# An eight-stage transformer kernel: dummy products moved to the first stage, the first transfers reordered, and other orders on ACT and DVE

## The chip, the cores and the metric

The program runs on all 8 cores of one Trainium2 chip, two dies of four cores. The cores exchange nothing: each computes 128 of the 1024 rows of the input (4 batches of 256 rows, two cores for a batch). The metric is the device time of the slowest core in microseconds (us). Before the change the median of three runs is 231.49 us (230.23 to 231.65).

## The reference

Eight residual steps `x = x + f(layernorm(x))`, in float32, on x of 4 x 256 x 256:

```
x = x + _L0_xattn_ref(_layernorm(x), ctx_512, ...)   # sim = (x kv) kv^T over the width, normalised, softmax
x = x + _L0_ffn_ref(_layernorm(x), ...)              # router, 16 experts of 176, top 4, and a shared expert of 704
x = x + _L1_xattn_ref(_layernorm(x), ctx_512, ...)   # 16 heads, latent queries and keys, rotary tables
x = x + _L1_ffn_ref(_layernorm(x), ...)              # weights to -1, 0, 1; activations to 8 bits; 256 -> 1024 -> 256
x = x + _L2_xattn_ref(ctx_512, _layernorm(x), ...)   # adjacency from the context: the 76 largest of 256 kept
x = x + _L2_ffn_ref(_layernorm(x), ...)              # 8 experts of 16, top 2
x = x + _L3_xattn_ref(_layernorm(x), ctx_512, ...)   # 16 heads, no rotary on the queries
x = x + _L3_ffn_ref(_layernorm(x), ...)              # router, 16 experts of 176, top 4, and a shared expert of 704
```

The quantizations are `xq = clip(round(x / s), -128, 127)` with `s = max|x| / 127 + 1e-5` of the row, and the same for the hidden row.

## The kernel before

Each engine has its instructions written out by hand, in one stream, with semaphores between the engines; no planner sets an order. What stands ahead of an instruction in its engine's stream has to be done, or at least issued, before it. All transfers are issued by SyncE (SP) in one order, and a transfer into a ring slot waits for that slot's readers.

The stages on TensorE (PE) are `l0_attention`, `ffn(0)`, `attention(0)`, `quantized` (with `adjacency`), `small_experts`, `attention(1)`, `ffn(1)`; DVE and ACT have functions of the same names, and GpSimd (POOL) does the powers for the norms and part of the splitting of weights.

**ffn.** The 3520 hidden columns are 7 groups of 512. For a group the gate and up matrices (`ringGU`, 1024 KB, 4 slots) and the down matrix (`ringD`, 512 KB, 4 slots) are loaded. Six of the seven groups are split: ACT makes a high part of the gate and the up matrix (`high`, L1156, two casts), DVE and POOL the low parts (L909, L1368, L1359), and PE does 12 products (L548) from these. One group is whole (L526, 4 products in float32). A PE iteration g is: gate and up of g, a fusion step if the table `FUSE_FFN` has one, transposes of g-1 (L558), down of g-2 (L566). An ACT iteration is: Silu of g, the copy of the fusion step, `high` of group g+2, the copy of the transposed hidden part g-1 (L1231).

**fusion steps.** The weights of the attentions are multiplied with each other ahead of their use (`fuse`, from `rawB` and `rawA`). Of the eight steps of the first attention two run at the end of `l0_attention` (L444, L455), four in ffn(0), two later.

**router.** DVE finds the four largest of 16 probabilities, from `pr` in SBUF (L855 to L877).

**attention.** Eight pairs of heads, in a software pipeline over t: PE does scores (L647), queries, transposes (L659), weighted sums (L669), output (L677); DVE the largest of a row (L982) and the division (L990); ACT multiplies the largest with the norm's factor (L1274), does the exponentials (L1277) and copies (L1265, L1285, L1292). In attention(0) DVE also quantizes the weights of the next stage in steps (L955, L957, L959), placed by `QUANT_AT`. In attention(1) the score banks are doubled, and ACT also casts weights for ffn(1) (L1156).

**quantized.** DVE scales, clips and rounds in three operations each for the activations (L1036, L1038, L1040) and the hidden row (L1071, L1073, L1075); between them it forms the adjacency sum (L1051 to L1056).

**dummy products.** `keep_clock(n)` issues n/2 products of 128x256 from `keys` whose result nobody reads (L427): 2 ahead of attention(0)'s transposes, 2 in `small_experts`, 2 in each of the first three iterations of attention(1), and 2 ahead of ffn(1)'s transposes.

## Time and profile before

| | |
|---|---|
| median of three runs | 231.49 us |
| the profiled execution's own time | 230.95 us |
| its span (slowest core, core 1) | 229.1 us |
| spans of the eight cores | 224.7 to 229.1 us |
| PE, DVE, ACT, POOL busy | 198.6, 133.3, 119.1, 54.8 us |
| DMA, page of the profile, first 97 us | 0.9 or more of the 16 engines busy in nearly every slice |
| PEclk, page of the profile | 9 (0.9 or more) in all slices but four between 131 and 155 us (7, 9, 6, 5) |

Times within the execution count from the span's start. A matrix product in float32 appears as two records, so "x12" products of the split kind are 12 records and "x8" of L526 are 4 products. The execution's time is 1.85 us above the span of its slowest core. The chain of waits follows the work that ended last back from the end; the timeline gives each instruction with the idle time before it and what released it.

### The profile page before, as it was taken

To read this page: it belongs to the slowest core of one execution; us is meant where nothing else is said; L and a number is where in the kernel's file an instruction comes from. 1 tells how busy PE (TensorE), PEld (TensorE's weight loads), DVE (VectorE), ACT (ScalarE), POOL (GpSimd) and SP (SyncE) were. 2 spreads that over 40 slices of the span, in tenths; PEclk is the share of its full clock that TensorE was granted. 3 is DMA by queue.
4 is the path that set the end of the run, shared out by engine and by line. 5 is a ranking of instruction groups with operands and counts; after the bars stand their busy time and mean duration, and the time that the engine had idled before them with its cause. 6 is when DMAs were issued, how large, how long until landed. Compare 5 with 4: busy or idle time off the path is not lost.

```text
span 229.1 us, 4496 instructions; the slowest of 8 cores (224.7 to 229.1 us)
## 1 busy us (share of the span) xinstructions
PE 198.6 (87%) x1293; PEld 143.0 (62%) x1293; DVE 133.3 (58%) x383; ACT 119.1 (52%) x271; POOL 54.8 (24%) x42
## 2 busy tenths in 40 slices
PE   0987979999999989999886856988879789899995
PEld 0654447787878768777554635736646447488884
DVE  2351799878442548798557846311756536967720
ACT  2144649674243746854566536435896516546220
POOL 1001478585000000000001001009080001937400
PEclk9999999999999999999999979659999999999999
DMA  5999999999999999995850450000505000072300
GB/s 96 294 305 334 336 318 364 334 343 329 341 336 327 338 325 332 267 225 119 240 184 4 142 226 3 0 0 0 183 6 184 3 0 0 0 277 93 92 0 23
DMA packets 8615, 41.94 MB, mean 183 GB/s; under 512 B 1104, under 2 KB 1936, under 8 KB 6416
## 3 DMA queue, kind: packets, MB, share of 16 engines
q1 hardware_dynamic: 8592, 41.66, 56.6%
q8 instruction: 11, 0.18, 0.3%
q14 instruction: 12, 0.10, 0.1%
HBM read 41.53 MB, written 0.13 MB: 182 GB/s over the span
## 4 chain that ended last, share of the span: by engine, by line
PE 52%; DVE 14%; DMA 11%; ACT 9%; issue 8%; SPq 4%; DVEq 1%; POOL 1%; ACTq 0%; POOLq 0%
PE banks L566 11%; DMA ringGU<-in_w 11%; PE banks L548 10%; PE banks L604 3%; ACT WORK L1277 3%; PE banks L558 3%; PE banks L647 3%; PE banks L677 2%; PE banks L669 2%; PE banks L455 2%; PE banks L659 2%; DVE WORK L982 2%; PE banks L616 2%; PE banks L427 2%; PE banks L635 2%
## 5 line engine op out<-in xcount | busy, mean ns | idle before, releaser
L548 PE MATMUL banks<-WGr,XTr 128*128 128x512 f32 x144 | 37.9, 411 | 1.2 <-POOL WGr L1359 1.1
L548 PEld LDWEIGHTS banks<-WGr,XTr 128*128 128x128 f32 x144 | 26.8, 188 | 8.4 <-issue 2.6
L1359 POOL TENSOR_TENSOR WGr<-ringGU,WGr 128x1024 fp32r<-128x1024 f32 x12 | 29.4, 2448 | 3.4 <-ACT WGr L1156 3.4
L1156 ACT CAST WGr<-ringGU 128x1024 fp32r<-128x1024 f32 x24 | 24.6, 1048 | 9.5 <-PE banks L548 5.0
L566 PE MATMUL banks<-ringD,WORK 128*128 128x256 f32 x112 | 26.2, 379 | 0.0
L1377 POOL TENSOR_TENSOR rstd<-vare,minus_half 128x1 f32<-128x1 f32 x9 | 5.2, 583 | 80.8 <-ACT twork L1125 53.4
L566 PEld LDWEIGHTS banks<-ringD,WORK 128*128 128x128 f32 x112 | 20.3, 190 | 2.3
L1368 POOL TENSOR_TENSOR WGr<-ringGU,WGr 128x512 fp32r<-128x512 f32 x12 | 17.3, 1444 | 14.9 <-ACT WGr L1156 10.2
L982 DVE TENSOR_REDUCE WORK<-banks 128x2 f32<-128x512 f32 x16 | 11.1, 692 | 14.6 <-PE banks L647 13.1
L1277 ACT ACTIVATE WORK<-banks,WORK,rstd 128x256 f32<-128x256 f32 x32 | 17.9, 562 | 1.5
L923 DVE SCALAR_TENSOR_TENSOR WORK<-banks,score,WORK 128x176 f32<-128x176 f32 (+12 forms) x46 | 14.5, 373 | 5.3 <-PE banks L548 3.7
L990 DVE TENSOR_SCALAR WORK<-WORK 128x256 f32<-128x256 f32 x32 | 12.8, 400 | 3.4
L909 DVE TENSOR_TENSOR WGr<-ringGU,WGr 128x512 fp32r<-128x512 f32 x10 | 13.3, 1330 | 2.3 <-ACT WGr L1156 2.3
L647 PE MATMUL banks<-keys,queries 64*128 64x256 f32 x64 | 11.2, 425 | 3.7 <-ACT queries L1265 3.7
L1377 POOL TENSOR_TENSOR small<-vare,plus_half 128x1 f32<-128x1 f32 x1 | 0.5, 547 | 53.3 <-DVE vare L799 53.3
L659 PE MATMUL banks<-ident,WORK 128*128 128x128 f32 x64 | 10.1, 280 | 3.0 <-ACT WORK L1285 2.3
L1231 ACT COPY WORK<-banks 128x512 f32<-128x512 f32 x14 | 8.2, 584 | 8.4 <-PE banks L558 8.3
L1274 ACT ACTIVATE WORK<-WORK,rstd 128x2 f32<-128x2 f32 x16 | 4.8, 299 | 13.6 <-DVE WORK L982 10.1
L677 PE MATMUL banks<-PF,WORK 128*128 128x256 f32 x32 | 11.1, 429 | 0.1
L455 PE MATMUL banks<-rawB 128*64 128x256 f32 x64 | 10.0, 437 | 1.0 <-ACT rotated L1134 1.0
L1285 ACT COPY WORK<-banks 128x512 f32<-128x512 f32 x16 | 9.4, 587 | 2.4 <-PE banks L659 2.3
L659 PEld LDWEIGHTS banks<-ident,WORK 128*128 128x128 f32 x64 | 7.0, 141 | 5.8 <-issue 5.7
(231 smaller groups left out, 366.4 us busy)
## 6 DMA issues: line engine op xcount, KB each, us to landing
ringGU<-in_w SPq DMA_DIRECT2D x14, 1024.0 KB, 9.0
ringD<-in_w SPq DMA_DIRECT2D x14, 512.0 KB, 13.3
rawB<-in_B SPq DMA_DIRECT2D x4, 960.0 KB, 23.6
rawB<-in_B SPq DMA_DIRECT2D x4, 896.0 KB, 12.4
rawA<-in_A SPq DMA_DIRECT2D x4, 896.0 KB, 12.8
ringGU<-in_w1ffn SPq DMA_DIRECT2D x3, 1024.0 KB, 16.0
rawA<-in_Wq SPq DMA_DIRECT2D x4, 512.0 KB, 11.3
rawA<-in_Kq SPq DMA_DIRECT2D x4, 384.0 KB, 13.0
```

The lines of the kernel that those rows point to most:

```text
L455: last = mm(bank[(q % 2) * C:(q % 2 + 1) * C, (q // 2) * D:(q // 2 + 1) * D], rKv[:, g, q, :], rWo[:, g, q, :], start=True, stop=True)
L548: last = mm(bank[:, :], XTr[:, x, k, :], WGr[:, m % 2, y, w, k * GW:(k + 1) * GW], start=(k == 0 and x + y == 0), stop=(k == KD - 1 and x ...
L566: last = mm(PB[6][:, 0:D], HT[:, n % 2, q * P:(q + 1) * P], ringD[:, ring_slot(f, g), q * D:(q + 1) * D], start=(g == 0 and q == 0), stop= ...
L647: last = mm(score_banks(l, t)[:, e, :], Q2[own, n % 2, :], keys[own, :], start=True, stop=True)
L659: last = tr(PB[7][:, (k * 2 + e) * P:(k * 2 + e + 1) * P], expw(l, t)[:, e, k * P:(k + 1) * P], ident[:, :])
L677: mm(PB[6][:, 0:D], CCT[:, n % 2, :], PF[:, t, :], start=(t == 0), stop=(t == PAIRS - 1)).then_inc(sem("y_done"), 1)
L923: last = v.scalar_tensor_tensor(hid[:, n % 2, lo:hi], PB[2 + n % 2][:, lo:hi], score[:, e:e + 1], sil[:, n % 2, lo:hi], ALU.mult, ALU.mult)
L982: v.tensor_reduce(nmx[:, n % 2, :], score_banks(l, t), AX.X, ALU.max, negate=True)\
L1156: sc.copy(WGr[:, m % 2, 0, w, :], ringGU[:, ring_slot(f, g), w * KD * GW:(w + 1) * KD * GW]).then_inc(sem(("gate_high", "up_high")[w]), 1)
L1277: sc.activation(expw(l, t)[:, e, :], score_banks(l, t)[:, e, :], ACT.Exp, bias=nmr[:, n % 2, e:e + 1], scale=rstd[:, 0:1], accum_out=esum[ ...
L1359: g_.tensor_tensor(WGr[:, m % 2, 1, 1, :], ringGU[:, ring_slot(f, g), o:2 * o], WGr[:, m % 2, 0, 1, :].bitcast(F32), ALU.subtract)\
L1368: g_.tensor_tensor(WGr[:, m % 2, 1, 0, GW:2 * GW], ringGU[:, ring_slot(f, g), GW:2 * GW], WGr[:, m % 2, 0, 0, GW:2 * GW].bitcast(F32), ALU ...
```

## The change

- `WARM_START`: 6, 1, 1, 1, 5 and 1 dummy products at six places of the first stage and the start of ffn(0), from a tile of ones that DVE sets first. All other dummy counts become 0.
- SP issues the first attention's weights (`rawB`) later, and the rotary tables and `identb` much later, than ffn(0)'s groups.
- The fusion steps of the first attention: none in `l0_attention`, one in each of ffn(0)'s iterations 1 to 6.
- ACT casts the second group's gate matrix after the copy of the transposed rows, not before.
- The router's probabilities (`odds`, `chosen`) lie in PSUM; the first round of the neighbours reads `SIM` itself, without a copy.
- attention(0): the last step of the second weight matrix (L959) moves behind the loop; the last query copy stands ahead of the last but one exponentials.
- quantized: two operations in place of three in both roundings; the adjacency sum stands behind the hidden row's rounding.
- attention(1): the product of largest and norm factor moves from ACT to DVE; the fusion's last copy and the cast `high(1, 0, 1)` move behind the first query copy and the first exponentials; `high(1, 1, ..)` is done at t = 4 and t = 6, not twice at t = 4.

SP's stream from the first group on, before and then now (`ringGU` and `ringD` are the groups, `rawB` the fusion weights, `mixing` the router's):

```order
L342 DMA ringGU<-in_w 128x2048
L312 DMA rawB<-in_B 128x1792
L306 DMA mixing<-in_mixing 128x596
L342 DMA ringGU<-in_w 128x2048
L348 DMA ringD<-in_w 128x1024
L342 DMA ringGU<-in_w 128x2048
L348 DMA ringD<-in_w 128x1024
L312 DMA rawB<-in_B 128x1792
L348 DMA ringD<-in_w 128x1024
L306 DMA identb<-in_identb 128x128
L342 DMA ringGU<-in_w 128x2048
```

```order
L344 DMA ringGU<-in_w 128x2048
L308 DMA mixing<-in_mixing 128x596
L344 DMA ringGU<-in_w 128x2048
L350 DMA ringD<-in_w 128x1024
L344 DMA ringGU<-in_w 128x2048
L314 DMA rawB<-in_B 128x1792
L350 DMA ringD<-in_w 128x1024
L344 DMA ringGU<-in_w 128x2048
```

The fourth group's matrices stand ahead of one `rawB` where they stood behind two, of two down matrices where they stood behind three, and of `identb`.

PE's stream from the end of the first stage into ffn(0), before and then now (L444 and L455 are fusion steps, now L446 and L457; L420, now L422, the transposes of the centred rows):

```order
L500 MATMUL banks<-WORK 128x256 x2
L444 MATMUL banks<-rawB 96x64 x8
L455 MATMUL banks<-rawB 64x256 x4
L420 MATMUL banks<-ident,XN 128x128 x2
L513 MATMUL banks<-mixing,XT 128x17 x2
L526 MATMUL banks<-ringGU,XT 128x512 x4
L548 MATMUL banks<-WGr,XTr 128x512 x12
L558 MATMUL banks<-ident,WORK 128x128 x4
```

```order
L507 MATMUL banks<-WORK 128x256 x2
L429 MATMUL banks<-AXsum 128x256 x5
L422 MATMUL banks<-ident,XN 128x128 x2
L429 MATMUL banks<-AXsum 128x256
L522 MATMUL banks<-mixing,XT 128x17 x2
L535 MATMUL banks<-ringGU,XT 128x512 x4
L557 MATMUL banks<-WGr,XTr 128x512 x12
L446 MATMUL banks<-rawB 96x64 x8
L567 MATMUL banks<-ident,WORK 128x128 x4
```

Five dummy products stand where the two fusion steps stood, and the first fusion step stands behind the second group's products.

ACT's stream at the start of attention(1), before and then now (L1265, now L1276, is the query copy; L1277, now L1289, the exponentials):

```order
L1145 COPY MFT<-banks 128x512
L1125 ACTIVATE twork,vare<-XN 128x257
L1147 COPY MF<-banks 128x2x256
L1156 CAST WGr<-ringGU 128x1024
L1265 COPY queries<-banks 128x128 x2
L1274 ACTIVATE WORK<-WORK,rstd 128x2
L1277 ACTIVATE WORK<-banks,WORK,rstd 128x256 x2
L1265 COPY queries<-banks 128x128
L1274 ACTIVATE WORK<-WORK,rstd 128x2
```

```order
L1159 COPY MFT<-banks 128x512
L1139 ACTIVATE twork,vare<-XN 128x257
L1276 COPY queries<-banks 128x128
L1161 COPY MF<-banks 128x2x256
L1276 COPY queries<-banks 128x128
L1289 ACTIVATE WORK<-banks,WORK,rstd 128x256 x2
L1170 CAST WGr<-ringGU 128x1024
L1276 COPY queries<-banks 128x128
```

The first query copy stands ahead of the fusion copy and the cast behind the first exponentials; the small product L1274 is gone from ACT.

```diff
-WARM_ATTENTION_NORM = (4, 0)
-WARM_EXPERTS_HIDDEN = 4
-WARM_FIRST_PAIRS = 4
-WARM_FFN_NORM = 4
+WARM_START = (12, 2, 2, 2, 10, 2)
+WARM_ATTENTION_NORM = (0, 0)
+WARM_EXPERTS_HIDDEN = 0
+WARM_FIRST_PAIRS = 0
+WARM_EXPERTS_NORM = (0, 0)
+WARM_FFN_NORM = 0
 SUMS_AT = (2, 4, 6)
-QUANT_AT = ((3, 4, 5), (6, 7, 8))
-SPLIT_AT = 4
+QUANT_AT = ((3, 4, 5), (6, 7))
+SPLIT_AT = (4, 6)
...
-        pk = sb("pk", [P, E])
+        odds, chosen = banks[:, 6, 320:320 + EX], banks[:, 6, 352:352 + E]
...
-        FUSE_FIRST, FUSE_FFN, FUSE_FILL = range(2), {2: range(2, 3), 3: range(3, 4), 4: range(4, 5), 5: range(5, 6)}, range(6, 8)
+        FUSE_FFN, FUSE_FILL = {g: range(g - 1, g) for g in range(1, NG)}, range(6, 8)
...
             def l0_attention():
+                pe.wait_ge(sem("warm_set"), 1)
+                keep_clock(WARM_START[0], PB[7], AX_)
                 pe.wait_ge(sem("ident_loaded"), 16)
...
                 last.then_inc(sem("sim_done"), 1)
-                fuse(0, FUSE_FIRST)
+                keep_clock(WARM_START[4], PB[7], AX_)
...
+                left = twork
                 if r == 0:
                     dve.wait_ge(sem("sim_copied"), 1)
-                    for t in range(LT):
-                        picked(v.tensor_copy(twork[:, t, :], SIM[:, t, :]))
+                    left = SIM
...
-                    v.tensor_reduce(nmx[:, n % 2, :], score_banks(l, t), AX.X, ALU.max, negate=True)\
-                        .then_inc(sem("max_done"), 1)
+                    most = v.tensor_reduce(nmx[:, n % 2, :], score_banks(l, t), AX.X, ALU.max, negate=True)
+                    if l == 1:
+                        link(most)
+                        if t == 0:
+                            dve.wait_ge(sem("rstd_ready"), norms[0])
+                        most = v.tensor_scalar(nmr[:, n % 2, :], nmx[:, n % 2, :], rstd[:, 0:1], None, ALU.mult)
+                    most.then_inc(sem("max_done"), 1)
...
                 if l == 0:
+                    weights_quantized(WQ_ORDER[1], 2)
                     for step in range(2):
                         weights_quantized(WQ_ORDER[2], step)
...
                 for half in halves:
-                    picked(v.tensor_scalar(hq2[:, half], hq[:, half], hr, -128.0, ALU.mult, ALU.max))
-                for half in halves:
-                    picked(v.tensor_scalar(hq2[:, half], hq2[:, half], 127.0, RNE, ALU.min, ALU.add))
-                for half in halves:
-                    v.tensor_scalar(hqb[:, half], hq2[:, half], RNE, None, ALU.subtract).then_inc(sem("q_quant"), 1)
-                    dve.wait_ge(sem("picked"), taken)
+                    picked(v.tensor_scalar(hq2[:, half], hq[:, half], hr, RNE, ALU.mult, ALU.add))
+                for c, half in enumerate(halves):
+                    dve.wait_ge(sem("picked"), taken + c)
+                    v.tensor_scalar(hqb[:, half], hq2[:, half], RNE + 127.0, RNE, ALU.min, ALU.subtract).then_inc(sem("q_quant"), 1)
...
-                fuse(0, FUSE_FIRST)
-                high(0, 1, 0)
 
             def ffn(f, stage):
                 squares(stage)
                 act.wait_ge(sem("centred_copied"), CENTRED.index(stage) + 1)
                 sc.copy(XTr[:, 0, :, :], XT[:, :, :]).then_inc(sem("xt_high"), 1)
+                if f == 0:
+                    high(0, 1, 0)
...
                 for t in range(PAIRS + 5 + l):
                     if l == 1 and 0 <= t - 1 < PAIRS:
                         query_copied(t - 1)
+                    if l == 0 and t == PAIRS:
+                        query_copied(t - 1)
+                    if l == 1 and t == 1:
+                        fuse(1, FUSE_LAST)
                     if 0 <= t - 2 < PAIRS:
                         exps(t - 2)
+                    if l == 1 and t == 2:
+                        high(1, 0, 1)
```

## Rows read from the trace of the kernel before

**Rows 1.** Cores: span and mean granted TensorE clock
```profile
core 1: 229.1 us, clock 0.970
core 3: 224.7 us, clock 0.992
```

**Rows 2.** Chain of waits: start us, us, what
```profile
9.83 24.20 DMA ringGU<-in_w
...
57.35 2.81 PE banks L548 x12
...
60.59 1.73 PE banks L566 x8
```

**Rows 3.** Timeline, 15 to 30 us: start, us, engine line [idle <-releaser]; then L526's min/median/max ns
```profile
15.72 0.48 DVE L811 TENSOR_SCALAR XN<-X,small 128x128 f32<-128x128 f32 x2
17.71 1.97 PE L455 MATMUL banks<-rawB 128*64 128x256 f32 x8 [1.00 <-ACT rotated L1134]
21.83 5.42 PE L526 MATMUL banks<-ringGU,XT 128*128 128x512 f32 x8
26.60 2.37 POOL L1359 TENSOR_TENSOR WGr<-ringGU,WGr 128x1024 fp32r<-128x1024 f32 x1 [2.97 <-ACT WGr L1156]
26.75 2.26 DVE L870 TENSOR_TENSOR pk<-pr,rest 128x16 f32<-128x16 f32 x1
...
L526 PE MATMUL banks<-ringGU,XT x16: 592/592/1201, 21.8 to 199.6; 128*128 128x512 f32 x16
```

**Rows 4.** Last group's transfer in ffn(0): its issue, and KB, us to landing
```profile
39.70 0.33 SPq L342 DMA_DIRECT2D ringGU<-in_w  x1
...
ringGU<-in_w SPq DMA_DIRECT2D x1, 1024.0 KB, 9.7
```

**Rows 5.** Timeline, attention(0), last pair
```profile
111.38 0.70 PE L647 MATMUL banks<-keys,queries 64*128 64x256 f32 x4 [0.93 <-ACT queries L1265]
...
111.62 1.22 DVE L959 TENSOR_SCALAR ringGU<-ringGU 128x2048 bf16<-128x2048 f32 x1
...
113.08 0.69 DVE L982 TENSOR_REDUCE WORK<-banks 128x2 f32<-128x512 f32 x1 [0.24 <-DVE ringGU L959]
```

**Rows 6.** Timeline, the quantized stage
```profile
123.93 0.42 DVE L1038 TENSOR_SCALAR WORK<-WORK 128x128 f32<-128x128 f32 x2
...
126.80 0.69 ACT L1323 ACTIVATE WORK<-banks,small 128x512 f32<-128x512 f32 x1 [1.08 <-PE banks L740]
...
128.51 0.75 DVE L1060 SCALAR_TENSOR_TENSOR WORK<-banks,small,WORK 128x512 f32<-128x512 f32 x1 [0.18 <-ACT WORK L1323]
...
133.41 0.75 DVE L1073 TENSOR_SCALAR WORK<-WORK 128x512 f32<-128x512 f32 x2
...
134.65 1.01 PE L749 MATMUL banks<-identb,WORK 128*128 128x128 bf16 x8 [2.27 <-DVE WORK L1075]
...
136.06 1.87 PE L756 MATMUL banks<-WBdown,WORK 128*128 128x256 bf16 x8 [0.40 <-ACT WORK L1327]
```

**Rows 7.** Timeline, small experts; then the PE window's busy us, granted clock, DMA
```profile
147.33 0.35 DVE L1102 SCALAR_TENSOR_TENSOR a<-a,small,score 128x128 f32<-128x128 f32 x1
...
148.01 2.07 PE L427 MATMUL banks<-keys 128*128 128x256 f32 x4
...
145.00:155.00 10.00, 9.28 (x37) 0.50 0.00 0
```

**Rows 8.** Timeline, attention(1)
```profile
156.09 1.05 ACT L1156 CAST WGr<-ringGU 128x1024 fp32r<-128x1024 f32 x1
...
159.21 0.30 ACT L1274 ACTIVATE WORK<-WORK,rstd 128x2 f32<-128x2 f32 x1
...
168.04 0.70 PE L647 MATMUL banks<-keys,queries 64*128 64x256 f32 x4 [1.10 <-ACT queries L1265]
...
171.53 0.70 PE L647 MATMUL banks<-keys,queries 64*128 64x256 f32 x4
...
174.46 0.70 PE L647 MATMUL banks<-keys,queries 64*128 64x256 f32 x4
```

More of the change, by code:

```diff
@@ L364, in _ @@
             gate_up_group(0, 2)
+            b_weights(0, 0)
             down_group(0, 1)
+            gate_up_group(0, 3)
+            down_group(0, 2)
+            gate_up_group(0, 4)
             b_weights(0, 1)
-            down_group(0, 2)
-            load(identb[:, :].bitcast(U16), "identb", "late_loaded")
-            gate_up_group(0, 3)
+            down_group(0, 3)
+            gate_up_group(0, 5)
+            down_group(0, 4)
+            b_weights(0, 2)
+            gate_up_group(0, 6)
+            down_group(0, 5)
+            a_weights(0, 0)
+            b_weights(0, 3)
+            down_group(0, 6)
             for dst, name in ((cosq[:, :, :], "cosq"), (sinq[:, :, :], "sinq")):
                 load(dst, name, "rope_loaded")
-            gate_up_group(0, 4)
-            down_group(0, 3)
-            b_weights(0, 2)
-            gate_up_group(0, 5)
-            down_group(0, 4)
-            gate_up_group(0, 6)
-            a_weights(0, 0)
-            down_group(0, 5)
-            b_weights(0, 3)
-            down_group(0, 6)
             a_weights(0, 1)
@@ L387, in _ @@
             quantized_weights(WQ_ORDER[2])
+            load(identb[:, :].bitcast(U16), "identb", "late_loaded")
             for g in range(NHG):
@@ L421, in centred_transposes, with keep_clock @@
                 last.then_inc(sem("centred_T"), 1)
-            def keep_clock(count, bank=PB[0]):
+            def keep_clock(count, bank=PB[0], source=keys):
                 for _ in range(count // 2):
-                    mm(bank[:, 0:S], keys[:, 0:P], keys[:, :], start=True, stop=True)
+                    mm(bank[:, 0:S], source[:, 0:P], source[:, :], start=True, stop=True)
             def fuse(l, some):
@@ L1189, in ffn @@
                 sc.copy(XTr[:, 0, :, :], XT[:, :, :]).then_inc(sem("xt_high"), 1)
+                if f == 0:
+                    high(0, 1, 0)
                 act.wait_ge(sem("logits_max"), f + 1)
                 act.wait_ge(sem("rstd_ready"), 3 if f == 0 else 9)
-                sc.activation(pr[:, 0:E], PB[6][:, 0:E], ACT.Exp, bias=nmax, scale=rstd[:, 0:1], accum_out=rsum)
-                sc.activation(pr[:, E:EX], PB[6][:, E:EX], ACT.Exp, scale=minus_rstd).then_inc(sem("logits_exp"), 1)
+                sc.activation(odds[:, 0:E], PB[6][:, 0:E], ACT.Exp, bias=nmax, scale=rstd[:, 0:1], accum_out=rsum)
+                sc.activation(odds[:, E:EX], PB[6][:, E:EX], ACT.Exp, scale=minus_rstd).then_inc(sem("logits_exp"), 1)
                 if f == 0:
@@ L1248, in attention @@
                     fuse(0, FUSE_FILL[:1])
-                else:
-                    fuse(1, FUSE_LAST)
-                    high(1, 0, 1)
                 base = l * PAIRS
@@ L1273, in exps @@
                         act.wait_ge(sem("rstd_ready"), 4 if l == 0 else 8)
-                    sc.activation(nmr[:, n % 2, :], nmx[:, n % 2, :], ACT.Copy, scale=rstd[:, 0:1]).then_inc(sem("bias_ready"), 1)
-                    act.wait_ge(sem("bias_ready"), n + 1)
+                    if l == 0:
+                        sc.activation(nmr[:, n % 2, :], nmx[:, n % 2, :], ACT.Copy, scale=rstd[:, 0:1]).then_inc(sem("bias_ready"), 1)
+                        act.wait_ge(sem("bias_ready"), n + 1)
                     for e in range(2):
@@ L1313, in attention @@
                         fuse(1, FUSE_DRAIN)
-                    if l == 1 and t == SPLIT_AT:
-                        gate_up_high(1, 1)
+                    if l == 1 and t in SPLIT_AT:
+                        high(1, 1, SPLIT_AT.index(t))
             def quantized():
```

54 lines of the change are left out of this document (29 added, 25 removed).

## Prediction

> **What bounds the kernel now.** The cores come first. They do the same work, yet their spans run from 224.7 to 229.1 us, and the slowest has the lowest mean granted clock [rows 1]. So part of the time is a matter of where each core's TensorE falls to half clock. The profiled execution took 230.95 us, 1.85 above its span and 0.54 below the median of 231.49.
>
> The chain of waits then shows which stage hangs on what. To 34.0 us it is one transfer: the fourth group's matrices, issued at 9.83, landed 24.2 us later because every byte queued ahead of them had to pass [rows 2]. From there to 66 us PE is busy without a gap, in a pattern of 2.81 us of split products, a fusion step of about 1 us, 0.4 of transposes and 1.73 of down products for each group [rows 2]. The page shows the DMA engines full until 97 us, so a faster PE in ffn(0) soon meets the transfers again. In attention(0) and in the quantized stage the chain lies on DVE [rows 5, 6], in the small experts on PE at half clock [rows 7], in attention(1) on ACT until the fifth pair and on PE after it [rows 8]. ffn(1) is PE's, and the change takes nothing from its products.
>
> **First stage and ffn(0).** The centred rows are written by 16.2 us, but PE is in the two fusion steps, the second of which ends at 19.7, and the first group's products start at 21.83 [rows 3]. Those products took 5.42 us, with records of up to 1201 ns against a median of 592 [rows 3]: most of them ran at the lower level, 1.2 GHz, and 4 products at 2.4 GHz would take 3.45. The change removes both: 19.7 - 16.2 = 3.5 us of fusion steps (one moves to the second iteration, where PE waits for POOL anyway) and about 2 us of slow products. The earlier small products of the stage gain perhaps 1 us more when PE is already warm. PE alone would be 5.5 to 6.5 us ahead at the fourth group. The twelve dummy records ahead of the first transposes cost nothing if the clock rises while they run; at half clock throughout, where four records took 2.07 [rows 7], they last 6.2 us from about 1.6 on and delay the transposes, which started at 6.05, by up to 1.8 us; the transfer-bound end of ffn(0) would take that up.
>
> That lead does not survive. Until the last group's matrices, 13,802 KB are transferred now (7 gate and up pairs of 1024, 5 down parts of 512, 3 rawB of 896, mixing 298, the first inputs 864, identb and tables 224); they landed at 39.70 + 9.7 = 49.4 us [rows 4]. Only the last 224 KB move behind, at 13,802 / 48.3 us worth 0.8 us: 48.6. From there ACT's two casts take 2.0 (at 1.05 each [rows 8]), the copy of the hidden part waits behind them, 0.6, then transposes and down of the group before, 0.4 + 1.7 and 0.2 of handovers, the split products 2.8, the sixth fusion step, which is new here, 1.0, transposes and down, 0.4 + 1.7: 59.5. Now that point is 60.59 + 1.73 = 62.3 [rows 2]. **-2.8 us.** Bounds: -1.0 if the transfers come a little later than in order, -6.0 if they do not bind.
>
> The probabilities in PSUM: L870, on 16 columns, took 2.26 us beside a POOL operation that ran from 26.60 to 28.97 and ended together with it [rows 3]. This goes, but gate_low and the high cast behind it are the later ones, so I cost it at 0 (-0.5 at best). The Trainium skill, SBUF — State Buffer, "Who interferes with whom", says that a VectorE instruction with both inputs in SBUF and a GpSimd instruction that reads SBUF exclude each other for their whole length, while one SBUF input does not contend. By that rule the 2.26 us fall to some 0.2, and the trace agrees with the first half. The removed copies of SIM are DVE time with slack behind it.
>
> **attention(0).** The last pair's maximum started at 113.08, directly behind L959 (1.22 us), while its scores had ended at 112.1 [rows 5]. Without L959, and with the query copy ahead of the exponentials (it was the releaser of these scores), it starts at about 111.9: 1.2 us. Behind it two fusion copies on ACT stay where they are, so I take **-0.9** (bounds 0 and -1.2). L959 and the two steps after it, 3.7 us, then run from about 115 to 118.7 and are covered by the last pair's way through PE, which ends after 119; without that cover they would cost their excess. The dummies ahead of the norm lay in PE's wait for DVE: 0.
>
> **quantized.** One operation of each rounding goes: 0.42 [rows 6], of which 0.4 is on the chain, and 0.75, of which 0.7. The four adjacency operations stood between 127.06 and 128.3, and the hidden product started at 128.51, though the Silu it needs had ended at 127.49 [rows 6]; it can start at 127.6: 0.9. They now lie in DVE's wait for the down products, and the down products wait for the first two of them; by my count they are done 0.2 us before. **-2.0** (bounds -1.2 and -3.0). The lower bound holds a further 0.8: PE idled 2.27 us ahead of L749, and L756 ran in 1.87 us at half clock, so 0.9 at full [rows 6]. With 1.4 us less idle the fall may not come.
>
> **small experts.** Two dummies ran from 148.01 to 150.08, while their follower's input was ready at 147.7: 2.0 us on the chain, because PE was at 0.50 for ten microseconds [rows 7]. At full clock they take half and end with the input. Which core is slowest varies, so **-0.5** (bounds 0 and -2.0).
>
> **attention(1).** ACT's cast of 1.05 us stood ahead of the first query copy [rows 8]; the scores come 0.9 earlier. The small product costs ACT 0.30 and a wait of 0.1 for each pair [rows 8]: 1.6 over four pairs. The pair of casts ahead of the fifth pair's scores (168.04, with ACT as releaser) is halved: 1.0. Against it, the first cast returns as a piece of 1.05 behind the first exponentials. 0.9 + 1.6 + 1.0 - 1.05 = 2.4. After that the period is PE's own, 174.46 - 171.53 = 2.93 us without a gap [rows 8], and nothing more is won; the new DVE operation (0.2 and a wait) lies in DVE's slack. The six dummies lay beside ACT. **-2.4** (bounds -1.0 and -3.5).
>
> **ffn(1).** The dummies ahead of it lay in a wait for DVE; the router reads PSUM in place of SBUF in a dozen small operations on the chain, between -0.3 and +0.3: 0.
>
> **Sum.** -2.8 - 0.9 - 2.0 - 0.5 - 2.4 = -8.6, so 222.35 for an execution like the profiled one, and **222.9** for the median. With the terms near their ends together, 218.5 to 226.
>
> **Rivals.**
> *TensorE stays slow.* For: the slowest core was at 0.50 for ten microseconds [rows 7], and the change drops dummies inside that stretch and behind it. The Trainium skill, TensorE: Matmul & The Clock Gate, "What's actually happening", says that half clock is the default and activity releases it; by that rule fewer products late mean more time at 1.2 GHz, which speaks against this change. The row agrees on the two levels. Against: behind that stretch PE is at full level again in the first pairs. Ten microseconds more at half clock cost about 4, the difference between the extreme cores [rows 1]: 226.9. Chance 0.15.
> *Slower than before.* The same mechanism, held through attention(1): a pair there is 2.93 us of PE work and would take about 5.4. Four pairs eat the whole gain (4 x 2.5 = 10); eight give 222.9 + 20 = 243, and even five give 235. It decides at the fourth cold pair. Against: even the slowest core's mean granted clock is 0.970 over the whole span [rows 1], so no fall lasted that long. Chance 0.04.
> *Transfers do not bind.* If the fusion weights behind the groups free more than I count, ffn(0) gives -6: 219.7. For: 1440 KB less stand ahead of the fourth group. Chance 0.13.
> *The gains lie beside the path.* ffn(0) gives 1.0, attention(1) 1.0: -5.4, 226.1. Chance 0.12.
> *The change does not do what it says.* The first dummies do not raise the clock: ffn(0) is slower at its start, but transfer-bound at its end, costing 1: 223.9. Chance 0.05. All terms cancel to within 1%: 0.02.
>
> **How the numbers follow.** The forecast has 0.49. Range 218.5 to 227: it leaves out the slower case, the null case and the outer parts of the first two rivals, together under 0.2. About 1% (2.3 us) is what a measurement can tell from no change. Faster by over 1%: all cases but two, 0.94. Same 0.02. Slower 0.04.
>
> **What would show it.** Records of L535 near 592 ns from the first one; its start near 16 us; the last group's cast starting when its transfer lands, near 48.6; the end of ffn(0) 2.8 us earlier; the maximum of the last pair right behind its scores; a shorter idle time ahead of the hidden row's transposes; the fifth scores of attention(1) near 2.4 us nearer to its start, and 2.93 us from there. A granted clock of 0.50 over more than 4 us after 155 us would make the first rival right, a PE wait for a fusion transfer in ffn(0) would make the first term wrong.

## The result and the profile after

The changed kernel took **243.36 us** (median of four runs, 241.85 to 244.85) against 231.42 for the kernel before: a ratio of 1.059, 95% interval 1.052 to 1.065. The forecast was 222.9 and its range ended at 227. In two of the four runs all eight cores, in the others four and six of them, had a mean granted clock of TensorE of 0.83 to 0.86, so the two medians compare kernels under different clocks; that the clock is the cause and not a disturbance beside it is what the experiments had to show.

Cores of the profiled run (span, mean granted clock), which took 244.63 us:

```profile
core 0: 240.7 us, clock 0.849
...
core 3: 242.3 us, clock 0.833
...
core 4: 238.0 us, clock 0.853
```

Before, the slowest core had 229.1 us and 0.970 [rows 1]. The page of the slowest core shows where the clock goes (PEclk in tenths, 40 slices), and how the chain of waits has moved to PE, which had 52% of it before:

```profile
PEclk9999888888877888888888888555579799999999
...
PE 70%; DMA 9%; DVE 7%; issue 5%; ACT 3%; SPq 3%; POOL 1%; DVEq 0%; ACTq 0%; POOLq 0%
```

The windows give it to the microsecond (us, then busy time of PE, PEld, DVE, ACT and POOL, the granted clock, DMA share, GB/s). Core 3:

```profile
20.00:21.00 1.00, 1.00 (x4) 0.50 (x3) 0.76 (x7) 0.98 (x3) 0.16 (x1) 1.00 1.08 310
21.00:22.00 1.00, 1.00 (x6) 0.81 (x5) 0.62 (x4) 1.00 (x1) 0.88 (x1) 0.95 0.95 308
22.00:23.00 1.00, 0.52 (x2) 0.04 (x1) 0.00 (x0) 0.99 (x4) 1.00 (x1) 0.81 0.93 320
181.00:182.00 1.00, 1.00 (x6) 0.45 (x5) 0.21 (x2) 1.00 (x4) 0.00 (x0) 0.81 0.03 8
182.00:183.00 1.00, 1.00 (x8) 0.84 (x8) 0.74 (x2) 0.94 (x2) 0.12 (x1) 0.97 0.00 0
```

and core 0:

```profile
70.00:71.00 1.00, 1.00 (x10) 0.90 (x9) 0.00 (x0) 0.59 (x1) 0.00 (x0) 1.00 1.08 325
71.00:72.00 1.00, 1.00 (x10) 1.00 (x9) 0.68 (x2) 0.00 (x0) 0.00 (x0) 0.83 1.01 306
230.00:231.00 1.00, 1.00 (x6) 0.82 (x5) 0.00 (x0) 0.23 (x1) 0.00 (x0) 0.90 0.00 0
231.00:232.00 1.00, 1.00 (x7) 0.78 (x6) 0.43 (x1) 0.46 (x1) 0.00 (x0) 1.00 0.00 0
```

A granted clock of **0.81** begins within a microsecond at full load and ends within a microsecond at full load, about 160 us later in both cases (21.7 to 182.1, and 71.1 to 230.5). It is neither 1.0 nor the 0.50 of [rows 7], and the trace of the kernel before has it nowhere. Cores 2 to 7 have it from 21.5 to 22.3 us on, cores 0 and 1 from about 71. So on six of the eight cores it begins before any place is reached at which the change took dummy products away. In the other runs it takes or spares cores 0 and 1, 2 and 3, 4 and 5, 6 and 7 together, and the cores of a spared pair have spans of 221 to 228 us, against 224.7 to 229.1 before (the two ends in [rows 1]): a gain was there, under a clock that took it back. The Trainium skill, TensorE: Matmul & The Clock Gate, "Seeing it yourself", knows this level: a limiter of the peak current that sets 13/16 of full clock, for a whole die, while the load lasts. The level agrees with the rows; the extent (pairs of cores, not dies) and the end (after 160 us, with the load unchanged) do not.

What the state costs here: on the chip called D below, cores of the kernel before had a median span of 226.1 us without it and 241.6 with it, cores of the changed kernel 222.6 and 238.6. So some 16 us in either kernel, and core for core the change is 3 to 3.5 us faster in either state.

### The profile page after: what moved, and what is told of

Its sections match the earlier page's. It is cut to its first block, busy times and chain, and to the rows that moved or that the text cites. A ratio compares the mean times of both kernels' runs of the same rounds, so it can differ in the third digit from the quotient of the medians.

```text
span 242.3 us, 4499 instructions; the slowest of 8 cores (238.0 to 242.3 us)
## 1 busy us (share of the span) xinstructions
PE 220.6 (91%) x1299; PEld 159.3 (66%) x1299; DVE 133.2 (55%) x386; ACT 118.3 (49%) x263; POOL 55.4 (23%) x42
## 4 chain that ended last, share of the span: by engine, by line
PE 70%; DMA 9%; DVE 7%; issue 5%; ACT 3%; SPq 3%; POOL 1%; DVEq 0%; ACTq 0%; POOLq 0%
PE banks L575 11%; PE banks L557 10%; DMA ringGU<-in_w 9%; PE banks L656 6%; PE banks L613 4%; PE banks L686 4%; PE banks L668 4%; PE banks L678 4%; PE banks L625 4%; PE banks L639 4%; PE banks L567 3%; PE banks L457 3%; PE banks L644 3%; PE banks L535 1%; PE banks L468 1%
## 5 line engine op out<-in xcount | busy, mean ns | idle before, releaser
L557 PE MATMUL banks<-WGr,XTr 128*128 128x512 f32 x144 | 40.0, 430 | 1.2 <-POOL WGr L1377 1.1
L557 PEld LDWEIGHTS banks<-WGr,XTr 128*128 128x128 f32 x144 | 28.8, 202 | 8.4 <-issue 2.5
L575 PE MATMUL banks<-ringD,WORK 128*128 128x256 f32 x112 | 28.8, 408 | 0.0
L575 PEld LDWEIGHTS banks<-ringD,WORK 128*128 128x128 f32 x112 | 22.1, 206 | 2.9
L1386 POOL TENSOR_TENSOR WGr<-ringGU,WGr 128x512 fp32r<-128x512 f32 x12 | 18.9, 1573 | 21.9 <-ACT WGr L1170 17.1
L1289 ACT ACTIVATE WORK<-banks,WORK,rstd 128x256 f32<-128x256 f32 x32 | 17.9, 563 | 9.5 <-DVE WORK L998 8.8
L656 PE MATMUL banks<-keys,queries 64*128 64x256 f32 x64 | 14.7, 543 | 2.4 <-ACT queries L1276 2.4
L668 PE MATMUL banks<-ident,WORK 128*128 128x128 f32 x64 | 12.2, 323 | 3.1 <-ACT WORK L1297 3.0
L678 PE MATMUL banks<-WORK,values 128*64 128x128 f32 x128 | 12.2, 319 | 0.0
L1245 ACT COPY WORK<-banks 128x512 f32<-128x512 f32 x14 | 8.2, 584 | 7.9 <-PE banks L567 7.7
L429 PE MATMUL banks<-AXsum 128*128 128x256 f32 x30 | 10.4, 492 | 1.6 <-DVE AXsum L1119 1.6
L567 PE MATMUL banks<-ident,WORK 128*128 128x128 f32 x56 | 9.4, 295 | 2.2 <-ACT WORK L1245 1.5
## 6 DMA issues: line engine op xcount, KB each, us to landing
rawA<-in_A SPq DMA_DIRECT2D x4, 896.0 KB, 13.3
```

The costliest lines, as they stand in the source:

```text
L557: last = mm(bank[:, :], XTr[:, x, k, :], WGr[:, m % 2, y, w, k * GW:(k + 1) * GW], start=(k == 0 and x + y == 0), stop=(k == KD - 1 and x ...
L567: last = tr(PB[4][:, q * P:(q + 1) * P], hid[:, n % 2, q * P:(q + 1) * P], ident[:, :])
L575: last = mm(PB[6][:, 0:D], HT[:, n % 2, q * P:(q + 1) * P], ringD[:, ring_slot(f, g), q * D:(q + 1) * D], start=(g == 0 and q == 0), stop= ...
L656: last = mm(score_banks(l, t)[:, e, :], Q2[own, n % 2, :], keys[own, :], start=True, stop=True)
L668: last = tr(PB[7][:, (k * 2 + e) * P:(k * 2 + e + 1) * P], expw(l, t)[:, e, k * P:(k + 1) * P], ident[:, :])
L678: last = mm(PB[5][e * C:(e + 1) * C, 0:P], values[:, k, :], PT[:, n % 2, k, e, :], start=(k == 0), stop=(k == LT - 1))
```

## The experiments

"Pairs" counts pairs of cores whose mean granted clock was under 0.90, out of four for each run. The count sees long stretches at 0.81 only; one that begins late does not bring the mean under 0.90. Pairs of one run are not independent of each other. The kernels of a group ran on one chip, together with the kernel before; the chips are called A to E. Each chip was measured at one time only, so what is said of a chip below may belong to that hour.

| kernel | start dummies | late dummies | chip | pairs | median us |
|---|---|---|---|---|---|
| changed (first measurement) | all | none | not recorded | 13 of 16 | 243.36 |
| e1_no_start_dummies | none | none | A | 5 of 24 | 239.63 |
| e4_first_block_alone | first 6 | none | A | 16 of 24 | 240.52 |
| e5_no_start_late_kept | none | all | A | 0 of 16 | 225.71 |
| e2_start_dummies_alone, orders of before | 14 of 15 | all | A | 0 of 36 | 231.31 |
| before | none | all | A | 1 of 48 | 230.59 |
| e3_start_and_late | all | all | B | 0 of 20 | 225.36 |
| e6_attention_pair_missing | none | all but attention(0) | B | 2 of 16 | 232.70 |
| e7_attention_pair_alone | none | attention(0) | B | 2 of 24 | 228.01 |
| e8_zero_source | all, of zeros | none | B | 12 of 24 | 243.51 |
| before | none | all | B | 0 of 28 | 230.27 |
| e9, e10, e11, e12 | all | ffn(1); attention(0); middle; none | C | 0 of 96 | 226.94, 228.06, 228.07, 228.57 |
| before | none | all | C | 0 of 48 | 230.24 |
| e13_changed_third | all | none | D | 11 of 32 | 241.53 |
| e14_dummies_only, orders of before | 14 of 15 | none | D | 18 of 28 | 247.76 |
| e15_late_removed_only, orders of before | none | none | D | 20 of 32 | 247.64 |
| e16_start_and_late_again | all | all | D | 5 of 24 | 236.93 |
| before | none | all | D | 9 of 44 | 243.27 |
| e17, orders of before | none | all but attention(0) | E | 19 of 24 | 244.60 |
| e18, orders of before | none | attention(0) | E | 0 of 24 | 233.87 |
| before | none | all | E | 3 of 44 | 231.65 |

**First group: is it the start dummies?** The 0.81 began some 20 us in, so my first theory was that dense work from 1.6 us on sets it off.

```diff
-WARM_START = (12, 2, 2, 2, 10, 2)
+WARM_START = (0, 0, 0, 0, 0, 0)        # e1
+WARM_START = (12, 0, 0, 0, 0, 0)       # e4
```

> The changed kernel with its 15 first-stage dummy products taken out; nothing put back. Theory (start dummies set it off): warm products on all eight cores from 1.6 us on bring the granted clock of 0.81 about 16 us later. Without them no core shows 0.81, mean clocks are near 0.97, and the time is 223 to 227 us: the forecast 222.9, plus what a half clock in the first products costs again (up to 2), plus half clock where the late dummies are missing. First rival (a denser ffn(0) sets it off: new order of transfers, moved fusion steps): 0.81 comes on most cores in ffn(0) all the same, mean clocks 0.83 to 0.86, time 241 to 245. Second rival (the missing late dummies): 0.81 again, 241 to 245.

> The changed kernel with the first 6 dummy products kept (the ones ahead of all work) and the other 9 of the first stage taken out. If the early rise of the clock is what counts, it is as the changed kernel: 0.81 on most cores, 240 to 245 us. If the sum of dense work between 7 and 22 us counts, no core or some cores reach 0.81: 223 to 235. Rival of the denser ffn(0): 241 to 245 as with any count.

e1 still had the 0.81 in four of six runs, in its trace from 75 us on; its two runs without took 226.7 and 227.4. e4 had it in every run.

e2 is the kernel before with the start dummies added, e5 the changed kernel with `WARM_START` zero and the four late constants back at `(4, 0)`, 4, 4 and 4.

> The kernel before with the dummy products of the first stage added (6, 1, 1, 1 and 5, from the tile of ones; the sixth place is left empty), all else as before, the late dummies too. Theory (start dummies set it off): 0.81 on most cores from about 22 us on, mean clocks 0.83 to 0.86; the kernel before is near 229 to 231 us and 0.81 cost the changed kernel about 20, so 245 to 252. First rival (the denser ffn(0)): no 0.81, clocks 0.97 to 0.99, 229 to 232 us.

> The changed kernel without the first-stage dummies and with the late ones of the kernel before put back; so the transfer order and the ACT and DVE orders alone. Theory (start dummies set it off): no 0.81, 222 to 226 us, at or below the kernel without any dummies by up to 3 us, since the late dummies keep the clock up around 150 us. First rival (denser ffn(0)): 241 to 245.

**The first theory falls**: e2 never shows 0.81, and runs as the kernel before (ratio 1.004, 1.000 to 1.008). e5 has none either, and at 225.71 us it is faster than both kernels (0.973, 0.963 to 0.982). What the kernels without 0.81 share is their late dummies. Where these are gone, the first six dummies do go with more of it on this chip: 16 of 24 pairs in e4, 5 of 24 in e1.

**Second group: which of the late ones, and do the ones ahead of them matter with it?**

```diff
+WARM_ATTENTION_NORM = (4, 0)           # e3: and EXPERTS_HIDDEN, FIRST_PAIRS, FFN_NORM = 4, start dummies kept
+WARM_ATTENTION_NORM = (0, 0)           # e6: e5 without this one place
+WARM_ATTENTION_NORM = (4, 0)           # e7: e1 with this one place
-            v.memset(AX_[:, :], 1.0)   # e8: the changed kernel, dummies from zeros
+            v.memset(AX_[:, :], 0.0)
```

> The changed kernel with all late dummy products of the kernel before put back beside the 15 of the first stage. So far a fall to 0.81 took whole pairs of cores (0 and 1, 2 and 3, ...), at about 21 or at 71 to 76 us. Theory (two triggers, each a burst of dense products with nothing ahead of it to soften the step: start dummies plus the new ffn(0) start give the fall at 21 us, the missing two dummies ahead of attention(0) the one at 71): the 21 us falls stay, those at 71 go; several pairs at 0.83 to 0.86, 238 to 243 us. Rival (the late dummies of the kernel prevent it altogether, by whatever way): no 0.81, clocks 0.97 to 1.00, 222 to 227 us.

> The kernel that was fastest so far (no dummies in the first stage, all late ones kept: 225.7 us) without the two dummy products ahead of attention(0). Theory (their absence opens the trigger at 71 us): about one pair of cores in five falls to 0.81 after 71 us, so about half of the executions take 237 to 241 us and the others 222 to 227. Rival (the other late dummies, near 150 us, matter): no 0.81 here, 222 to 227 in all executions.

> The changed kernel with no dummies but the two products ahead of attention(0). Theory (these two close the trigger at 71 us): no core at 0.81, some at 0.50 near 150 us, 224 to 228 us. Rival (the late ones near 150 us matter): as with no dummies at all, one pair in five at 0.81 and half of the executions at 237 to 247 us.

> The changed kernel with its dummy products made from a tile of zeros in place of ones; the dummies give PE the same work in time. If what counts is that PE is already at full clock and busy when ffn(0) begins, nothing changes: two to four pairs at 0.81, 240 to 245 us. If the switching of the array in the dummies themselves counts, the falls at 21 us become rarer, those at 71 us stay as with no dummies: half of the executions at 222 to 227.

The late dummies again kept the clock at full (e3, 0 of 20, 0.979 with 0.970 to 0.988), although the first 21 us of e3 are those of the changed kernel. Without the place ahead of attention(0) two of four runs fell (e6). With it alone one run of six fell by the count of the table, but e7's trace holds something that I had not expected: on core 1 the 0.81 begins at 190.3 and on core 0 at 190.5, and neither is in the count, since their means were 0.939 and 0.955. On core 1 that is some 10.5 us after the other place where dummies had stood, ahead of ffn(1). PE had idled 1.09 us there, dropped to 0.50 and come back to full. Its timeline:

```profile
179.77 0.49 PE L422 MATMUL banks<-ident,XN 128*128 128x128 f32 x2 [1.09 <-DVE XN L822]
```

and the windows of the same core (columns as above):

```profile
184.00:187.00 3.00, 3.00 (x12) 2.38 (x11) 1.92 (x9) 2.23 (x3) 1.07 (x1) 0.79 0.00 0
188.00:191.00 3.00, 3.00 (x13) 1.96 (x12) 3.00 (x3) 2.87 (x4) 3.00 (x2) 0.96 0.00 0
194.00:200.00 6.00, 6.00 (x27) 5.04 (x27) 2.66 (x7) 2.73 (x4) 0.95 (x1) 0.81 0.69 241
```

With zeros in place of ones the 0.81 still comes (e8, 12 of 24, from just under 22 us on in its trace), so it does not need the ones. The changed kernel with ones did not run on this chip, so whether zeros make it rarer is not shown.

**Third group: one late place at a time, and the changed kernel unaltered as control.**

```diff
+WARM_FFN_NORM = 4                                  # e9
+WARM_ATTENTION_NORM = (4, 0)                       # e10
+WARM_EXPERTS_HIDDEN = 4; WARM_FIRST_PAIRS = 4      # e11
```

> The changed kernel with one late place filled again: the two dummy products ahead of ffn(1)'s transposes. So far every kernel with all late dummies kept its clock (0 of 72 pairs of cores at 0.81 in three kernels, start dummies or not), though their first 21 us equal those of kernels in which half of the pairs fell there. Theory A (one late place decides, this one: without it PE falls to half clock near 180 us and steps back to full in the dense ffn(1)): no 0.81, 222 to 228 us. Theory B (it is the place ahead of attention(0)): as changed, 2 to 4 pairs of 4 at 0.81, 238 to 245 us. Theory C (the more releases from half to full clock in an execution, the more falls to 0.81, wherever they are): fewer pairs than in the changed kernel, 1 to 2 of 4, median still 236 to 242.

> The changed kernel with one late place filled again: the two dummy products ahead of attention(0). Theory A (the place ahead of ffn(1) decides): as changed, 2 to 4 pairs of 4 at 0.81, 238 to 245 us. Theory B (this place decides): none, 222 to 228. Theory C (the number of releases): as with theory A less one pair at most.

> The changed kernel with the dummies in the small experts and in the first three pairs of attention(1) put back, the places ahead of attention(0) and ffn(1) left empty. Theories A and B: 0.81 as changed, 238 to 245 us. Theory C (the number of releases; these places hold one or two of the three or four falls to 0.50): clearly fewer pairs, 0 to 1 of 4, and a median of 224 to 240. Theory D (these products decide alone): none, 222 to 227.

> The changed kernel once more, unaltered, on the same chip as its three variants, since the kernels so far ran on different chips. If the falls to 0.81 belong to the kernel: 241 to 245 us, 2 to 4 pairs of cores at 0.81 in each execution (13 of 16 before). If they belonged to the chip of the first measurement: 223 to 227.

The control decided more than the variants: **on chip C the unaltered change took 228.57 us and was faster than before** (0.988, 0.982 to 0.994), without any 0.81. The state belongs to the chip (or the hour) as well as to the kernel, and this group could tell nothing on its cause. It did give a clean trace of the change, used below.

**Fourth group: the parts of the dummy change alone, beside the change.**

> The changed kernel, unaltered, as the control on this chip. If this chip shows the 0.81 state as the first did: 241 to 245 us, 2 to 4 pairs of cores of 4 at 0.81. If it is like the last chip: 225 to 229 us and no core at 0.81, and then the three kernels beside it can only show their times at full and half clock.

> The kernel before with its late dummy products removed and those of the first stage added (without the sixth place): the dummy part of the change alone. If the dummies make the 0.81 state: as many pairs as in the changed kernel beside it, 245 to 252 us. If it needs the new orders too: none, and 232 to 236 us, slower than before by the half clock around 150 us (in the last call the missing late dummies cost about 2 to 3).

> The kernel before with its late dummy products removed and nothing added. If their absence is what opens the 0.81 state: about one pair in five at 0.81, half of the executions at 243 to 250 us. If the state needs the first-stage dummies: none, 231 to 235 us.

> The changed kernel with all late dummies put back, the first-stage ones kept (225.4 us before, 0 of 20 pairs at 0.81). If the late dummies prevent the state on any chip: 224 to 228 us again beside a changed kernel at 241 to 245. If it was chance: pairs at 0.81 here as in the changed kernel.

Chip D shows the state in the kernel before too, in 9 of 44 pairs. With nothing changed but the late dummies gone (e15) it was 20 of 32 and every run; adding the start dummies to that (e14) made no more, 18 of 28. The changed kernel with late dummies put back had 5 of 24, as few as before. So the late dummies do not prevent it on such a chip. In the orders of before, their absence makes it about three times as frequent; in the changed kernel the step is smaller, 11 of 32 pairs against 5 of 24, which so few runs hardly tell apart. The changed kernel was not slower than the one before here: 241.53 against 243.27 us. In every trace of this group that has it, the 0.81 begins between 74 and 77 us.

**Fifth group: the one place.** Both are the kernel before but for this:

```diff
-WARM_ATTENTION_NORM = (4, 0)
+WARM_ATTENTION_NORM = (0, 0)           # e17, all other late ones kept
-WARM_EXPERTS_HIDDEN = 4                # e18, the same for FIRST_PAIRS and FFN_NORM
+WARM_EXPERTS_HIDDEN = 0
```

> The kernel before without the two dummy products ahead of attention(0), the other late ones kept. Theory (the idle stretch there, 1.1 us in place of 0.2, and the full load behind it set the fall to 0.81 off, on a chip that shows it): more than half of the pairs of cores at 0.81 with an onset near 71 us, nearly every execution at 242 to 246 us. Rival (the number of releases from half clock later on counts): as the kernel before beside it. On a chip without the state: 229 to 232 us.

> The kernel before with only the two dummy products ahead of attention(0); those of the small experts, of attention(1) and ahead of ffn(1) are gone. Theory (the place ahead of attention(0) decides): no more pairs at 0.81 than in the kernel before beside it; undisturbed executions at 231 to 235 us, since half clock costs more around 150 us. Rival (the number of releases): about as with all late dummies missing, more than half of the pairs at 0.81, 246 to 249 us. On a chip without the state: 231 to 235 us.

**19 of 24 pairs against none, on one chip.** Two products of 1.03 us in all, taken from PE's wait for DVE, made the kernel before 6% slower (1.063, 1.056 to 1.069). Timeline of PE on core 0 of e17:

```profile
63.08 3.62 PE L566 MATMUL banks<-ringD,WORK 128*128 128x256 f32 x16
67.79 0.50 PE L420 MATMUL banks<-ident,XN 128*128 128x128 f32 x2 [1.09 <-DVE XN L811]
68.32 0.90 PE L444 MATMUL banks<-rawB 64*96 64x64 f32 x16
```

The windows of that core before and after the fall (columns as above):

```profile
68.00:72.00 4.00, 3.96 (x42) 3.22 (x41) 0.42 (x1) 1.67 (x5) 0.55 (x1) 1.00 1.03 351
74.00:78.00 4.00, 3.68 (x35) 3.23 (x33) 1.96 (x4) 1.86 (x5) 0.00 (x0) 0.81 1.00 332
```

All eight cores of this trace fell between 72 and 74 us. The same timeline in e18, where the two products fill the wait and 0.23 us of idle time is left:

```profile
63.41 3.62 PE L566 MATMUL banks<-ringD,WORK 128*128 128x256 f32 x16
66.87 1.03 PE L427 MATMUL banks<-keys 128*128 128x256 f32 x4
68.12 0.49 PE L420 MATMUL banks<-ident,XN 128*128 128x128 f32 x2 [0.23 <-DVE XN L811]
```

and its window, at full clock:

```profile
74.00:78.00 4.00, 3.49 (x39) 3.13 (x39) 2.27 (x4) 2.25 (x5) 0.00 (x0) 1.00 1.04 344
```

Since e18 lacks the other late dummies, it pays in half clock: 233.87 us, ratio 1.012 (1.007 to 1.017).

## Where the forecast held and where it failed

The unaltered change on chip C (e12, profiled at 226.34 us, slowest core 1 with 224.6) can be set against the sum term by term. The marks are the starts of the operations that write X; core 1 of e12 as an example:

```profile
L954 DVE SCALAR_TENSOR_TENSOR X<-banks,X x2: 425/425/425, 65.7 to 222.0; 128x256 f32<-128x256 f32 x2
...
L1037 DVE TENSOR_TENSOR X<-X,banks x1: 420/420/420, 118.7 to 118.7; 128x256 f32<-128x256 f32 x1
L1091 DVE SCALAR_TENSOR_TENSOR X<-banks,small,X x1: 484/484/484, 133.7 to 133.7; 128x256 f32<-128x256 f32 x1
...
L1039 DVE SCALAR_TENSOR_TENSOR X<-banks,X x1: 425/425/425, 181.8 to 181.8; 128x256 f32<-128x256 f32 x1
```

Medians of these marks over the eight cores, in us; a term is the difference of the stage's length:

| end of | before | e12 | term, forecast | term, e12 | e5 (late dummies kept) | term, e5 |
|---|---|---|---|---|---|---|
| ffn(0) | 66.5 | 63.8 | -2.8 | -2.7 | 63.5 | -3.0 |
| attention(0) | 120.3 | 116.8 | -0.9 | -0.8 | 116.5 | -0.8 |
| quantized | 137.7 | 132.1 | -2.0 | -2.1 | 131.5 | -2.4 |
| adjacency, small experts | 149.8 | 143.7 | -0.5 | -0.5 | 143.1 | -0.5 |
| attention(1) | 183.9 | 179.1 | -2.4 | **+1.3** | 177.5 | **+0.3** |
| ffn(1) | 223.7 | 220.1 | 0 | **+1.2** | 217.2 | -0.1 |

**First stage and ffn(0): held in the median, not on the slowest core.** The products start right behind the router's, at full speed (records of 592 ns from the first, 3.68 us where they took 5.42 [rows 3]), the last group's cast follows its transfer at 48.88 where I had 48.6, and the down products start at 59.78, against 60.59 [rows 2]:

```profile
16.79 3.68 PE L535 MATMUL banks<-ringGU,XT 128*128 128x512 f32 x8
...
48.88 1.99 ACT L1170 CAST WGr<-ringGU 128x1024 fp32r<-128x1024 f32 x2 [4.19 <-DMA ringGU<-in_w]
...
51.96 3.35 PE L575 MATMUL banks<-ringD,WORK 128*128 128x256 f32 x8
...
59.78 1.89 PE L575 MATMUL banks<-ringD,WORK 128*128 128x256 f32 x8
```

That is 0.8 us earlier on this core, and not the 2.8 that the term says. On all cores PE now waits for the copy behind the two casts of the last group, 1.2 to 2.1 us at about 51 us. On cores 1 and 3 the granted clock fell to 0.50 behind this wait: the down products took 3.35 and 2.89 us, and 1.89 on the other six. These two end ffn(0) at 65.7 and 65.1, the others at 63.3 to 64.1. The forecast had PE's wait for the last group in its sum, but not what the wait does to the clock.

Transfers bind, and more than I had it: without any start dummy ffn(0) ends at 63.5 (e5), no later than with them. The term belongs to the order of transfers and the moved fusion steps; the 15 start dummies are worth nothing.

**attention(0) and quantized: held.** The last maximum waits for its scores alone (0.30 us, from PE), and L970, the L959 of before, starts at 114.38; PE's idle time ahead of the transposed hidden row is 0.94 where it was 2.27, and the down products run at full clock in 1.03 where they took 1.87 [rows 5, 6]:

```profile
111.31 0.69 DVE L993 TENSOR_REDUCE WORK<-banks 128x2 f32<-128x512 f32 x1 [0.30 <-PE banks L656]
...
131.32 0.72 PE L758 MATMUL banks<-identb,WORK 128*128 128x128 bf16 x8 [0.94 <-DVE WORK L1082]
132.58 1.03 PE L765 MATMUL banks<-WBdown,WORK 128*128 128x256 bf16 x8 [0.54 <-ACT WORK L1345]
```

**The step that made the prediction wrong** is the price of nothing for taking dummies out of waits, above all one clause on attention(0): "The dummies ahead of the norm lay in PE's wait for DVE: 0." They did lie in a wait, and their time did cost nothing. What they did for what comes after was never asked: e17 and e18 show that on a susceptible chip these two products decide on 0.81 for about 160 us, some 16 us of time. In the run measured first this covers cores 0 and 1, which fell at 71. Cores 2 to 7 fell near 22 us. That the late dummies bear on these falls too is what e3 against e8 says (0 of 20 pairs and 12 of 24 on chip B, alike up to 66 us but for the zeros); how they can is open. The working took the granted clock to have the two levels that the rows showed, so the rival for the slow side was half clock held through attention(1), at 243 us and a chance of 0.04. That its time was met is luck, since the mechanism was another: half clock is part of it (the slowest core ran at 0.50 from 154 to 177 us), but 0.81 over 160 us is the bulk.

**The forecast misses without the 0.81 as well.** On chip C the change took 228.57 us, above the range that ended at 227. The forecast terms add up to -8.6; the marks of e12 give -3.6 (223.7 to 220.1), and nearly all of the difference lies in the last two rows of the table.

**The first rival was half right, too.** On chip C, where no 0.81 came, the missing late dummies still cost 1.0 us in attention(1) and 1.3 in ffn(1) (e12 against e5, which ran on chip A). Windows of e12's core 1 (columns as above): half clock beyond 155 us, and a fall again ahead of ffn(1).

```profile
145.00:155.00 10.00, 7.26 (x39) 4.09 (x38) 4.33 (x13) 5.14 (x16) 3.83 (x4) 0.84 0.00 0
155.00:160.00 5.00, 4.86 (x20) 3.16 (x17) 4.03 (x8) 2.87 (x9) 1.52 (x1) 0.50 0.48 162
180.00:190.00 10.00, 7.95 (x32) 5.66 (x29) 5.37 (x28) 3.72 (x9) 1.63 (x2) 0.83 0.00 0
```

**attention(1): the term of -2.4 is wrong by itself**, since e5 with its full clock has +0.3. The working called DVE's time there slack. Timeline of e12, core 1, in attention(1), around the first and the last stretched division:

```profile
153.00 1.03 ACT L1170 CAST WGr<-ringGU 128x1024 fp32r<-128x1024 f32 x1
...
153.80 0.35 DVE L1006 TENSOR_SCALAR WORK<-WORK 128x256 f32<-128x256 f32 x1
...
154.17 2.35 POOL L1377 TENSOR_TENSOR WGr<-ringGU,WGr 128x1024 fp32r<-128x1024 f32 x1 [2.78 <-ACT WGr L1170]
154.34 2.33 DVE L1006 TENSOR_SCALAR WORK<-WORK 128x256 f32<-128x256 f32 x1
156.59 0.68 DVE L993 TENSOR_REDUCE WORK<-banks 128x2 f32<-128x512 f32 x1
...
157.70 0.56 ACT L1289 ACTIVATE WORK<-banks,WORK,rstd 128x256 f32<-128x256 f32 x1 [0.61 <-DVE WORK L998]
...
167.26 2.44 DVE L1006 TENSOR_SCALAR WORK<-WORK 128x256 f32<-128x256 f32 x1
...
171.52 0.56 ACT L1289 ACTIVATE WORK<-banks,WORK,rstd 128x256 f32<-128x256 f32 x1 [1.66 <-DVE WORK L998]
```

Each cast that ACT makes releases POOL's subtraction of the low part, and the division that meets it on DVE takes 2.33 us in place of 0.35, ending as POOL ends (156.67 and 156.52). Before, POOL's two long subtractions met one division (1.83 to 2.00 us on the eight cores); the cast that was moved behind the first exponentials, and the pair that was split in two, make them meet two on every core. In e12 one or two more, of 1.1 and 1.4 us, follow on six cores; in e5 there are none, but the two are there with 2.17 and 2.37 us. Against 0.35 for a division alone that is 3.8 us of stretch in e5 where it was 1.5 to 1.7, about as much more as the term lost. The next maximum queues behind the stretched division, and since the small product moved from ACT to DVE, the exponentials queue behind the maximum. The same kind of row had been in the prediction (L870, 2.26 us beside POOL [rows 3]), and the rule beside it, the Trainium skill, SBUF — State Buffer, "Who interferes with whom", names `tensor_scalar` among the operations that can take the port pair that GpSimd also uses. The trace agrees: the division, a `tensor_scalar` with one tensor in SBUF as its input, is held up as long as POOL works. The prediction had told the rule as if one such input kept an operation clear of GpSimd, and I applied it to the router and not to the stage where casts moved. That the stretch is what costs the 2.4 us is read from the traces; no kernel with only the casts moved was run.

## What stays open

- Why 1.1 us of idle time at that place leads to 0.81 and 0.23 us does not. The order is in the traces (idle, then a fall 5 to 11 us later), but idle time alone is not enough: in e13, on core 4, PE idled 2.05 us ahead of 51.85 and kept its full clock, idled 1.09 ahead of 65.31 and fell to 0.81 at 74.4. No run filled the wait with anything but products, so the gap and the products in it are not told apart either. That it is a step of current is a reading by the name that the page of the Trainium skill named above gives the level.
- The falls near 21 us (first measurement and e8), and near 25 in e4, where PE had come back from half clock at 21.7. In the first measurement no idle time of that kind lies ahead of them; on core 3 PE had waited for at most 0.24 us since 13.3:

```profile
16.93 0.59 PE L522 MATMUL banks<-mixing,XT 128*128 128x17 f32 x4 [0.24 <-DVE XT L825]
17.36 3.68 PE L535 MATMUL banks<-ringGU,XT 128*128 128x512 f32 x8
```

- Whether the start dummies have a part in it. On chips A and B kernels with start dummies and no late ones had more pairs at 0.81 (28 of 48) than kernels with neither (5 of 24), on chip D they had not (e14 against e15). e3 and e16 begin alike and had few or none. How a dummy behind 66 us can bear on a fall at 21 I cannot say, unless what an execution leaves behind counts for the next.
- What makes a chip susceptible, and whether it stays so: the kernel before had between none and 9 of 44 pairs on the five.

The best version is the change without start dummies and with the late ones kept: 225.71 us beside 230.59 (e5). With the start dummies as well (e3) it took 225.36 beside 230.27, so these neither help nor hurt by more than the runs tell. On chip D that kernel took 236.93 beside 243.27 (e16), still the fastest of its group, but under 0.81 on some pairs.

## What to carry to other kernels

A filler product has two prices: the time that it takes, and what the clock does when it is gone. A filler in a wait costs nothing on its own row, so taking it out gains nothing there, and its removal has to be argued from the clock alone, at each place for itself. Where all cores of a chip run dense products, look at the granted clock of every core in many runs and on more than one chip: the same kernel had 0.81 in none of 24 pairs on one chip and was faster than the kernel before, and in 13 of 16 where it was first measured, and was 6% slower. And when a cast or copy is moved, follow what it releases: here POOL's work, which then lay beside DVE operations on the path.

## What the runs showed of the hardware that was not expected

- A third level of the granted clock, 0.81, taken by pairs of cores (0 and 1, 2 and 3, 4 and 5, 6 and 7), for 158.7 to 162.7 us on all 32 traced cores where it began before 80 us, and with the same length in both cores of a pair; with PE under full load at its end in the rows shown; it costs this kernel some 16 us.
- It depends on the chip or the hour: the unaltered change had 0 of 24 pairs on C and 11 of 32 on D, the kernel before 0 of 48 and 9 of 44.
- 1.03 us of products in a wait ahead of attention(0) decide on it on one chip: 19 of 24 pairs without them, 3 of 44 with them (e17 against the kernel before), none of 24 with them alone (e18). The idle time left there is 1.09 and 0.23 us.
- A division of 256 columns on DVE, 0.35 us alone, took 2.2 to 2.4 beside one POOL subtraction of 2.35.
